# Ids on ScalarE's queue, two units split ahead of the evictions, and two more banks in an eight-core LoRA stack

## The edit

The two small loads that GpSimd issued (ids and bias) are issued by ScalarE, ahead of its table load. The gathers of agu, of the first part of bgu and of ad wait for other, later counts. Unit 4 is split ahead of the rows r0 and unit 5 right behind them. In the loop the split of a unit stands behind the low part of the row, at rows 1, 2, 4, 5, 6 and 7, and the agu factors come at row 5 instead of 3. Rows 4 and 5 collect in `proj[2]` and `proj[3]`, rows 6 and 7 in `acc[2]` and `acc[3]`, and TensorE waits for an eviction only ahead of rows 6 and 7, and ahead of the next layer.

```diff
@@ -99,6 +99,7 @@
 WARM_BASE, WARM_STEP = 99, 365
 WIDE = range(KH - 1)
 HIDDEN_LAG = 2
+UNIT_AT = {1: 6, 2: 7, 4: 8, 5: 9, 6: 10, 7: 11}
 
 
 def bgu_part(f):
@@ -168,6 +169,7 @@
         bgu_rule = sb("bgu_rule", [P, 2, BGU_PARTS], I32)
         acc = [ctx.enter_context(nc.psum_tensor(f"acc{i}", [P, 2 * TB], F32)) for i in range(4)]
         proj = [ctx.enter_context(nc.psum_tensor(f"proj{i}", [P, 2 * TB], F32)) for i in range(4)]
+        x1_bank = acc + [proj[2], proj[3], acc[2], acc[3]]
         out_bank = acc + [proj[1]]
         t0, tgu, td = proj[0], proj[1], proj[2]
         tuv = proj[0][:, 0:TB]
@@ -304,9 +306,6 @@
             for t in (warm_w, warm_x):
                 nc.gpsimd.iota(t[:], [[-WARM_STEP, t.shape[1]]], base=WARM_BASE, channel_multiplier=WARM_STEP,
                                allow_small_or_imprecise_dtypes=True).then_inc(warm_made, 1)
-            pool.dma_start(ids_rule_sb[:], ids_rule).then_inc(ids_in, 16)
-            pool.dma_start(bias_mask_sb[:], bias_mask).then_inc(bias_mask_in, 16)
-
             nc.gpsimd.memset(bgu_rule[:, 0, :], BGU_PARTS).then_inc(bgu_ruled, 1)
             for n in range(BGU_PARTS):
                 nc.gpsimd.memset(bgu_rule[:, 1, n:n + 1], n).then_inc(bgu_ruled, 1)
@@ -316,11 +315,12 @@
             pool.wait_ge(rows_known, 1)
             gather(G_A0, a0_raw[:], a0)
             gather(G_B0, b_raw[0:GRP], b0)
+            pool.wait_ge(split_done, split_count(4))
             gather(G_AGU, agu_raw[:], agu)
-            pool.wait_ge(split_done, split_count(4))
+            pool.wait_ge(x1_split, 1)
             pool.wait_ge(rows_known, 2)
             gather_bgu(0)
-            pool.wait_ge(x1_split, 2)
+            pool.wait_ge(x1_split, 4)
             gather(G_AD, ad_raw[:], ad)
             pool.wait_ge(act_split, 1)
             gather_bgu(1)
@@ -478,6 +478,8 @@
                     rounded(tail_act[0:TAIL, :], hidden[0:TAIL, f % 2, :]).then_inc(act_hi, 1)
                     rounded(tail_rows[0:TAIL, :], hidden[0:TAIL, f % 2, :]).then_inc(act_hi, 1)
 
+            act.dma_start(ids_rule_sb[:], ids_rule).then_inc(ids_in, 16)
+            act.dma_start(bias_mask_sb[:], bias_mask).then_inc(bias_mask_in, 16)
             act.wait_ge(warm_set, 1)
             nc.scalar.activation(warm[:], warm[:], ACT.Silu)
 
@@ -495,14 +497,15 @@
                 if W_PARTS[n][0] == 2:
                     a0_hi()
             b0_hi()
+            unit_hi(RING)
             round_rows(t0, T_0)
+            unit_hi(RING + 1)
             for m in range(KH):
-                if m < KH - 1:
-                    unit_hi(m + RING)
-                if m == 3:
+                x1_round(m)
+                if m == 5:
                     agu_hi()
-                x1_round(m)
-            unit_hi(KH - 1 + RING)
+                if m in UNIT_AT:
+                    unit_hi(UNIT_AT[m])
             bgu_hi(0)
             round_rows(tgu, T_GU)
             for f in range(FULL):
@@ -634,11 +637,11 @@
             def x1(m):
                 dve.wait_ge(group_done, m + 1)
                 done = x1_part if m in WIDE else x1_done
-                nc.vector.scalar_tensor_tensor(res[:, m, :], acc[m % 4][:, 0:TB], bias_sb[:, m:m + 1], res[:, m, :],
+                nc.vector.scalar_tensor_tensor(res[:, m, :], x1_bank[m][:, 0:TB], bias_sb[:, m:m + 1], res[:, m, :],
                                                ALU.add, ALU.add).then_inc(done, 1)
                 if m in WIDE:
                     dve.wait_ge(x1_part, m + 1)
-                    nc.vector.tensor_tensor(res[:, m, :], acc[m % 4][:, TB:2 * TB], res[:, m, :], ALU.add
+                    nc.vector.tensor_tensor(res[:, m, :], x1_bank[m][:, TB:2 * TB], res[:, m, :], ALU.add
                                             ).then_inc(x1_done, 1)
 
             def x1_low(m):
@@ -716,17 +719,18 @@
             dve.wait_ge(bias_mask_in, 16)
             dve.wait_ge(zeroed, N_ZEROED)
             b0_lo()
+            unit_lo(RING)
             sum_rows(t0, T_0)
             dve.wait_ge(t_rounded, T_0)
             rows_of(r0, rows_sum).then_inc(rows_ready, 1)
+            unit_lo(RING + 1)
             for m in range(KH):
                 x1(m)
-                if m < KH - 1:
-                    unit_lo(m + RING)
-                if m == 3:
+                x1_low(m)
+                if m == 5:
                     agu_lo()
-                x1_low(m)
-            unit_lo(KH - 1 + RING)
+                if m in UNIT_AT:
+                    unit_lo(UNIT_AT[m])
             bgu_lo(0)
             sum_rows(tgu, T_GU)
             dve.wait_ge(t_rounded, T_GU)
@@ -805,13 +809,13 @@
 
 
             def add_b0(m):
-                mm(bank(m), b_first[:, tile(m)], r0[:], stop=True).then_inc(group_done, 1)
+                mm(x1_bank[m][:, 0:TB], b_first[:, tile(m)], r0[:], stop=True).then_inc(group_done, 1)
 
             pe.wait_ge(warm_made, 2)
             for _ in range(WARM_UP):
                 mm(tgu[:, 0:TB], warm_w[:], warm_x[:], True, True)
             for m in range(KH):
-                if m >= 4:
+                if m >= KH - 2:
                     pe.wait_ge(x1_done, m - 3)
                 if m >= RING:
                     unit_ready(m)
@@ -821,9 +825,9 @@
                     if m == 0:
                         pe.wait_ge(x_split, part_of(X_PARTS, k) + 1)
                     if m in WIDE:
-                        wide(acc[m % 4][:], m, k, x_both[:, k], k == 0)
+                        wide(x1_bank[m][:], m, k, x_both[:, k], k == 0)
                     else:
-                        thrice(bank(m), m, k, xhi[:, k, :], xlo[:, k, :], k == 0)
+                        thrice(x1_bank[m][:, 0:TB], m, k, xhi[:, k, :], xlo[:, k, :], k == 0)
                 if m == 1:
                     pe.wait_ge(factor_done, F_A0)
                     pe.wait_ge(zeroed, N_ZEROED)
@@ -863,6 +867,7 @@
 
 
             pe.wait_ge(factor_done, F_AGU)
+            pe.wait_ge(x1_done, 2)
             for k in range(KH):
                 pe.wait_ge(x1_split, k + 1)
                 ins = project_gu(k)
```

## What the kernel has to compute

```python
x = x + (x @ W.T + b + (x @ A[id0]) @ B[id0] * 2)                    # layer 0, W 1024 x 1024, rank 16
gate = x @ W_gate.T + 0.5 * (x @ A_gate[id1].T) @ B_gate[id1].T       # layer 1, F = 2752
up   = x @ W_up.T   + 0.5 * (x @ A_up[id1].T) @ B_up[id1].T
act  = silu(gate) * up
x = x + (act @ W_down.T + 0.5 * (act @ A_down[id1].T) @ B_down[id1].T)
x = x + (x @ B2[id2].T) @ A2[id2].T                                  # layer 2, low rank only
x = x + (x @ B3[id3].T) @ A3[id3].T                                  # layer 3, low rank only
```

## The kernel as it stood

| | us |
|---|---|
| measured, median of 3 (lowest to highest) | 247.28 (245.83 to 247.34) |
| the profiled execution, device time | 246.98 |
| its span on core 0, the slowest; the others | 245.2; 240.2 to 245.0 |
| PE busy, PEld busy | 229.9 (94%), 203.4 (83%) |
| DVE busy, ACT busy, POOL busy | 161.4 (66%), 128.9 (53%), 19.8 (8%) |
| mean granted TensorE clock by core | 0.970 to 0.995 of full |

### Its profile

The page is one execution under the profiler, slowest core; times in us unless marked ns, Lnnn a source line. Parts: engine busy times, 40 slices in busy tenths (PEclk is TensorE's granted clock), DMA queues, the critical chain, the costliest instruction groups (busy, mean ns, idle before and its releaser), DMA issues.

```text
span 245.2 us, 3483 instructions; the slowest of 8 cores (240.2 to 245.2 us)
## 1 busy us (share of the span) xinstructions
PE 229.9 (94%) x1352; PEld 203.4 (83%) x1352; DVE 161.4 (66%) x253; ACT 128.9 (53%) x213; POOL 19.8 (8%) x34
## 2 busy tenths in 40 slices
PE   7179999999999999999999999999999999999980
PEld 6168889888888888988888988888988888888970
DVE  1346899579866677657888657866856565565223
ACT  3345665468755567545777547755744433333010
POOL 8220110004410100000200000000000000000000
PEclk9659999999999999999999999999999999999996
DMA  5999665535995565453596544544574445600005
GB/s 79 203 297 333 204 228 193 195 151 193 289 314 215 174 234 184 183 180 108 190 291 229 182 168 138 179 174 170 187 262 171 174 171 179 242 11 0 0 0 174
DMA packets 8768, 44.43 MB, mean 181 GB/s; under 512 B 1104, under 2 KB 2016, under 8 KB 4528
## 3 DMA queue, kind: packets, MB, share of 16 engines
q1 hardware_dynamic: 7632, 40.37, 48.8%
q0 software_dynamic: 1120, 3.84, 5.4%
HBM read 43.16 MB, written 1.05 MB: 180 GB/s over the span
## 4 chain that ended last, share of the span: by engine, by line
PE 86%; DMA 4%; SPq 4%; DVE 2%; ACT 1%; issue 0%; DVEq 0%
PE acc L776 82%; DMA raw<-in_weights 4%; PE proj L776 4%; SPq L265 2%; SPq L261 1%; DVE res L769 1%; DVE b_first L548 1%; ACT whi L342 0%; DVE wlo L539 0%; ACT rows_hi L342 0%; DVEq L111 0%; DVE r L631 0%; DVE r_uv L631 0%; DVE rows_sum L627 0%
## 5 line engine op out<-in xcount | busy, mean ns | idle before, releaser
L776 PE MATMUL acc<-x_both,whi 128*128 128x512 f32 (+1 forms) x424 | 147.5, 390 | 6.9 <-DVE x_both L539 6.9
L776 PE MATMUL acc<-x_both,wlo 128*128 128x256 f32 x408 | 115.3, 283 | 0.0
L539 DVE TENSOR_TENSOR wlo<-raw,whi 128x1024 fp32r<-128x1024 f32 (+2 forms) x76 | 88.7, 1167 | 29.3 <-ACT whi L342 29.3
L776 PEld LDWEIGHTS acc<-x_both,whi 128*128 128x128 f32 x424 | 79.6, 190 | 22.4 <-issue 7.7
L342 ACT ACTIVATE whi<-raw 128x1024 fp32r<-128x1024 f32 (+2 forms) x76 | 76.5, 1007 | 18.4 <-PE acc L776 13.4
L776 PEld LDWEIGHTS acc<-x_both,wlo 128*128 128x128 f32 x408 | 78.3, 192 | 1.3
L776 PE MATMUL acc<-act_both,whi 128*128 128x512 f32 (+1 forms) x189 | 59.6, 370 | 0.0
L776 PE MATMUL acc<-act_both,wlo 128*128 128x256 f32 x168 | 47.0, 280 | 0.0
L776 PEld LDWEIGHTS acc<-act_both,whi 128*128 128x128 f32 x189 | 34.1, 188 | 5.8
L776 PEld LDWEIGHTS acc<-act_both,wlo 128*128 128x128 f32 x168 | 31.7, 189 | 0.1
L342 ACT ACTIVATE x_both<-res 128x256 fp32r<-128x256 f32 (+2 forms) x20 | 9.2, 461 | 38.5 <-DVE res L654 16.7
(11 more groups left out here) (109 smaller groups left out, 137.4 us busy)
## 6 DMA issues: line engine op xcount, KB each, us to landing
raw<-in_weights SPq DMA_DIRECT2D x33, 1024.0 KB, 6.1
raw<-in_weights SPq DMA_DIRECT2D x4, 512.0 KB, 8.5
out_y<-res SPq DMA_DIRECT2D x3, 256.0 KB, 3.3
raw<-in_weights SPq DMA_DIRECT2D x4, 128.0 KB, 8.1
res<-in_x SPq DMA_DIRECT2D x2, 256.0 KB, 7.8
raw<-in_weights SPq DMA_DIRECT2D x2, 256.0 KB, 8.9
raw<-in_last_weights SPq DMA_DIRECT2D x1, 512.0 KB, 3.5
res<-in_x SPq DMA_DIRECT2D x1, 384.0 KB, 10.0
```

Source lines behind the costliest of these rows:

```text
L539: return nc.vector.tensor_tensor(dst, src, hi.bitcast(F32), ALU.subtract)
L776: return pe.matmul(dst, stationary, moving, start=start, stop=stop)
```

## Forecast, written ahead of the run

The prediction took TensorE to bound the kernel after 26 us, with VectorE and ScalarE only just ahead in layer one. It summed 247.3 + 5.9 (late unit 9) - 1 (earlier ids and gathers) to about 252.2 us, range 248.8 to 255.8.

## On the chip

New time over old: 1.0313, so slower.

| | before | after |
|---|---|---|
| ratio, changed to before, 95% interval | 1 | 1.0313 (1.0245 to 1.0381) |
| median; runs behind the ratio | 246.56 us (245.71 to 247.34) | 253.46, 254.35 and 254.93 us |
| profiled execution, span of core 0 | 245.2 us | 251.7 us |
| PE busy, DVE busy, ACT busy | 229.9, 161.4, 128.9 us | 235.4, 162.7, 128.9 us |

The change makes the kernel 3.1% slower: 246.56 x 0.0313 = 7.7 us.

The account below looks back on a forecast made before the run.

Parts of the forecast that it names:

- 3.5 against 2.3 us: Layer one's row loop: a step with a unit turns serial on VectorE and ScalarE, about 3.5 us instead of 2.3.
- 5.9 - 1 = 4.9 us: Unit 9 at 47.5 us where TensorE wants it at 41.6, +5.9; unit 3 and its chain perhaps 1 us sooner.
- 20.4 were forecast: Serial steps from r0 to unit 9: 1.75, 1.8 twice, 3.5 three times, 4.5 for row 5, together 20.4 us.
- 0.3 us later: r0: about 1.3 us later through unit 4's split; unit 3 and the chain behind it perhaps 1 us sooner.
- The missed term: Granted clock: if the long stall lowers it, 1 to 3 us are added; not in the sum of 252.2 us.
- late weights: Start of layer two: unit 9 ready at 47.5 us, TensorE wants it at 41.6; +5.9 us, without slack behind.
- Unit 4 ahead of r0: Chain to r0: unit 4's subtraction, about 1.2 us on VectorE, makes r0 about 1.3 us later than 25.8 us.
- Ids and bias on ScalarE's queue: Early stretch: earlier ids start gathers sooner, agu leaves the crowded stretch; unit 3 and its chain may come 1 us sooner.
- The extra banks: Row collection in layer one: the banks take away a wait that the profile does not have; no time gained.

## Looking back

### Why the prediction was right in its direction and its range, and left out one term

- **Main cause: in the loop over the rows of the first layer VectorE and ScalarE take turns instead of working side by side.** The split of a weight unit used to run between the eviction of a row and its low part, while the other engine did its share. Put behind the low part, it makes a step with a unit take 3.51 us instead of 2.32, and TensorE stands still for 3.1 and 0.8 us at the start of the second layer. With only this order put back in the changed kernel, it took 247.60 us against 246.41 us of the kernel before, a ratio of 1.0059 instead of 1.0313: 6.3 of the 7.7 us. With only this order put into the kernel before, it took 255.93 against 247.29 us. The prediction said 3.5 against 2.3 us; that step was right.
- **TensorE has no slack behind it.** The prediction read from the timeline that unit 9 was ready only 1.2 us ahead of its first use, and put that use 5.9 - 1 = 4.9 us later. It was 3.85 us later on the profiled core (45.47 instead of 41.62 us) and 4.9 us later on the median of the eight cores (45.6 instead of 40.7 us). From r0 to the split of unit 9 the profiled core took 20.1 us, where 20.4 were forecast. r0 was to come 0.3 us later: it came 0.5 us sooner on this core and 0.7 us later on the median core, and two kernels with the same code up to there differed by 0.5 us on that core.
- **The missed term: the granted clock.** The prediction left it out of its sum and mentioned 1 to 3 us only as an addition, if the clock fell. It fell, to half for some 7 us on the profiled core, behind a stop of TensorE of 3.1 us and in a second one of 0.8 us. With matmuls that nobody needs in these stops the clock stayed full and the kernel took 251.75 us, ratio 1.0211: the clock costs 1.0% or 2.5 us of the slowest core. On the profiled core 3.85 us of late weights and 2.9 us of slow clock make 6.7 us, against 6.5 us of span. The Trainium skill, in TensorE: Matmul & The Clock Gate, "What's actually happening", says that the throttled state is the default and activity releases it; the trace agrees, with 0.50 granted behind the stop and 1.00 with the stop filled.
- **Where luck helped.** The forecast was a loss of 4.9 us, and 7.7 us were measured. On the profiled core the late weights were rated some 1 us too high and the clock 2.9 us too low, and the two errors take from each other; on the median core the late weights were as forecast and the clock is the miss.
- **Unit 4 ahead of r0.** Forecast 1.3 us later; measured 1.2 us on the median core with the new loads in place, and 1.5 to 1.95 us with the old ones, where ScalarE also waits for the load of unit 4 itself (1.7 us on one core). The prediction priced the subtraction and not this load. Unit 4, agu at row 5 and the banks, with the old order in the loop and the old loads, took 250.37 against 247.29 us, 3.3 us more by the ratio of 1.0132; TensorE waited 1.6 to 4.3 us for r0, and on five of the eight cores its clock fell.
- **Ids and bias on ScalarE's queue.** The forecast took off 1 us for them and the later gathers. Put into the kernel before alone, they gave a ratio of 1.0025 (1.0000 to 1.0050): nothing is gained at the end. With unit 4 ahead of r0 and the old order in the loop they took the ratio from 1.0132 to 1.0059, 1.8 us. So what they give depends on what stands ahead of r0; in the changed kernel, with its order in the loop, they were not tried apart. Alone, the ids land 2.7 to 3.9 us after their issue instead of 5.0 to 8.4, and unit 3 is rounded 0.5 us sooner on the median core (19.4 instead of 19.9 us). x is split at 11.5 instead of 12.5 us, but two kernels with the old loads had 11.4 and 11.5 us, so no gain for x is shown.
- **The extra banks.** The prediction said they remove a wait that the profile does not have; no trace here shows a wait of TensorE for an eviction in that layer, before or after. The banks alone were not tried.
- **What a reader of the waits could be misled by.** The profile puts 3.1 us under the agu factors. With these moved two rows ahead, waits of 1.2 and 2.9 us for the two weight units stand there instead, and cores 0 to 3 ended at 252.0 to 252.8 us against 250.4 to 251.7.

### What to carry to other kernels

When two engines hand a small piece back and forth (eviction, rounding, low part), the long independent piece belongs between the hand-overs, not behind them: VectorE's share of work was the same to 1%, only its place changed, and the kernel lost 3%. Before moving work in an in-order queue, add up the chain to the first thing that the bounding engine needs next, loads included: here a unit moved ahead of r0 brought ScalarE's wait for its load with it. A stop of TensorE such as this one can be priced twice, the stop and the time at the low clock behind it; some matmuls that nobody needs, put into it, gave the second part back. And a part of a change that gives nothing alone can give something beside another part, as the loads did.

### What the runs showed of the hardware

- On core 0 the clock fell late: granted 1.00 through the whole stop of 3.1 us, 0.50 from about 44.8 to 51.6 us, most of it with TensorE busy.
- Equal stops did not have equal prices. When the order alone was changed, stops of 0.4 to 1.2 us on core 0 left the clock at full, and it fell only near the end of one of 2.9 us. All eight cores had this last stop; on cores 2 and 7 the clock stayed at full, and from the first read of unit 9 to the last projection they took 6.1 us, the other six 7.4 to 8.8 us.
- A load of 15 KB on GpSimd's queue took 8.4 us to land on core 0, on ScalarE's 2.7 us; over the eight cores it was 5.0 to 8.4 us and 2.7 to 3.9 us (instruction, count, KB, us from issue to landing; before, then after):

```profile
ids_rule_sb<-in_ids_rule POOLq DMA_DIRECT2D x1, 15.0 KB, 8.4
```

```profile
ids_rule_sb<-in_ids_rule ACTq DMA_DIRECT2D x1, 15.0 KB, 2.7
```

The Trainium skill, in DMA: Bandwidth & Descriptors, "Specifications", gives about 1 us to the first byte for the path of GpSimd and 0.6 us for that of SyncE and ScalarE. The measured gap here is 5.7 us on core 0 and 1.1 to 4.5 us on the others, so most of it is something else than that latency; what it is stays open.
